# Moving fp4 decoding and a weight cast, and filling twelve TensorE waits with zero products, in an eight-stage transformer kernel

## The diff under test

Six things are done. Layer 0's attention decodes tile 2 behind the first two maxima and the turned probabilities, no longer around them, and later tiles move back accordingly; steps 2 and 3 of tile 6 go to the fp4 stage, where the extra steps begin two iterations sooner. The remainder of the first half of the norm's features is taken from PSUM and no longer from the SBUF copy. The last three copies of ScalarE in layer 2's linear attention become a function that runs in the next stage, behind the rounding of the first head weights. `keep_busy` is called in more waits, and more often in two of those that had it. Nothing else is changed.

```diff
@@ class Norm: remainder
-        if self.keep and k == 0:
-            return V.tensor_tensor(rest, self.features_out[:, 0, :], top, ALU.subtract)
         if self.scale is None:
             return V.tensor_tensor(rest, c.ps[:, k, :], top, ALU.subtract)
@@ l0_attention: VectorE
-            decode(nc, dve, c, 2, 0, 2)
...
             maximum(0)
-            decode(nc, dve, c, 2, 2, 3)
             maximum(1)
             keep_turned(0)
-            decode(nc, dve, c, 2, 3, 4)
-            decode(nc, dve, c, 3, 0, 1)
             keep_turned(1)
-            decode(nc, dve, c, 3, 1, 4)
+            decode(nc, dve, c, 2)
             maximum(2)
             maximum(3)
-            decode(nc, dve, c, 4)
+            decode(nc, dve, c, 3)
+            decode(nc, dve, c, 4, 0, 1)
             keep_mixed(0)
+            decode(nc, dve, c, 4, 1, 2)
             add(0)
             add(1)
             keep_turned(2)
             keep_turned(3)
+            decode(nc, dve, c, 4, 2, 4)
             decode(nc, dve, c, 5)
-            decode(nc, dve, c, 6)
+            decode(nc, dve, c, 6, 0, 2)
             keep_mixed(1)
@@ ffn_stage: TensorE
             if last:
-                keep_busy(nc, c, 6, 24)
+                keep_busy(nc, c, 6, 32)
+            if residual is not None:
+                keep_busy(nc, c, 2, 11)
             norm.tensor(pe, wait=False)
@@ ffn_stage: VectorE, fp4
-                    if 3 <= j < 7:
-                        decode_step(nc, dve, c, 7, j - 3)
+                    if 1 <= j < 7:
+                        decode_step(nc, dve, c, 6 + (j + 1) // 4, (j + 1) % 4)
@@ small_head_attention: TensorE (norm is None in layer 3 alone)
+            if norm is None:
+                keep_busy(nc, c, 5, 29)
             stack(0)
             stack(1)
             for p in range(AHEAD):
                 plain_scores(p)
+                if norm is None and p + 2 == 8:
+                    keep_busy(nc, c, 5, 7)
@@ l2_linear_attention: TensorE
                 last.then_inc(out_done.sem, 1)
+            keep_busy(nc, c, 0, 9)
             pe.wait_ge(out_kept.sem, out_kept.at(4))
@@ l2_linear_attention: ScalarE
+        def finish(act):
             act.wait_ge(back.sem, back.at(1))
             nc.scalar.activation(mixedT[:, 0, :], ps[:, 4, :], ACT.Identity, scale=c.gate[:, 2:3])\
                 .then_inc(back_act.sem, 1)
             for half in range(2):
                 act.wait_ge(seen.sem, seen.at(half + 1))
                 nc.scalar.copy(flat(c.x[:])[:, half * 2 * D:(half + 1) * 2 * D], ps[:, 6 + half, :]).then_inc(added.sem, 1)
+        c.finish_l2x = finish
@@ l2_self_attention: TensorE
-            norm.tensor(pe)
+            keep_busy(nc, c, SC, 20)
+            norm.tensor(pe, wait=False)
+            keep_busy(nc, c, SC, 8)
+            norm.ready(pe)
...
+            keep_busy(nc, c, SC, 5)
             project(H - 1, (H - 1) % 4, True)
@@ l2_self_attention: ScalarE
             top_qkv(0, 0, 16)
+            c.finish_l2x(act)
             norm.scalar(act)
@@ l3_queries: TensorE
-            norm.tensor(pe)
+            keep_busy(nc, c, 2, 13)
+            norm.tensor(pe, wait=False)
+            keep_busy(nc, c, 2, 3)
+            norm.ready(pe)
@@ l3_output: TensorE
-            keep_busy(nc, c, 2, 10)
+            keep_busy(nc, c, 2, 14)
...
+            keep_busy(nc, c, 6, 8)
             pe.wait_ge(reduced.sem, reduced.at(1))
```

## What the kernel has to compute

```python
x = x + tanh(g_xattn[0]) * L0_xattn(layernorm(x), ctx, ctx, wq, wk, wv, wo)      # one head of 256
x = x + tanh(g_ffn[0])   * L0_ffn(layernorm(x), nvfp4 gate/up/down, scales)      # 2048 wide, 4-bit weights
x = x + tanh(g_xattn[1]) * L1_xattn(layernorm(x), ctx, ctx)                      # 16 heads of 16, causal
x = x + tanh(g_ffn[1])   * L1_ffn(layernorm(x), ...)                             # 8 experts, top 2, and a shared one
x = x + tanh(g_xattn[2]) * L2_xattn(layernorm(x), ctx, ctx, mask, ...)           # linear attention, 64 features
x = x + tanh(g_ffn[2])   * L2_ffn(layernorm(x), ...)   # rmsnorm, self-attention of 16 heads x 128, 16 experts top 6
x = x + tanh(g_xattn[3]) * L3_xattn(layernorm(x), ctx, ctx, ...)                 # sign-binarized projections, quantised
x = x + tanh(g_ffn[3])   * L3_ffn(layernorm(x), ...)                             # 8 experts, top 2

def dequant_nvfp4(W_packed, scales, block=32):
    idx = stack([W_packed & 15, W_packed >> 4 & 15], -1).reshape(N, -1)
    return (NVFP4_LUT[idx].reshape(N, K // block, block) * scales[:, :, None]).reshape(N, K)
```

## Baseline

| what | before |
|---|---|
| median of three runs | 871.81 us (869.64 to 875.18) |
| the profiled execution | 875.8 us, span 874.0 us |
| mean granted TensorE clock | 0.969 |
| TensorE busy | 790.8 us (90%) |
| VectorE busy | 544.0 us (62%) |
| ScalarE busy | 313.6 us (36%) |
| GpSimd busy | 239.2 us (27%) |

### One profiled run, no edit

How to read it: one execution, slowest core, us unless ns; L and a number is a source line. 1 busy time by engine, 2 the same in 40 slices (tenths; PEclk the granted TensorE clock), 3 DMA queues, 4 the chain that set the end, 5 groups by cost and what they waited for, 6 DMA issues and landing times.

```text
span 874.0 us, 13507 instructions
## 1 busy us (share of the span) xinstructions
PE 790.8 (90%) x4742; PEld 585.9 (67%) x4742; DVE 544.0 (62%) x1172; ACT 313.6 (36%) x544; POOL 239.2 (27%) x148
## 2 busy tenths in 40 slices
PE   8689999999899999489999997999998599878998
PEld 4366888454578866378888885788886233346887
DVE  5877654577587562236565556695555578566854
ACT  1125443655533202233433433333331266613331
POOL 3504441300244334222222220244441100014441
PEclk9799999999999999889999999899999899998999
DMA  9701456000222003521111000222312000002220
GB/s 330 188 0 46 76 85 83 1 2 3 99 88 88 25 1 55 175 78 49 49 49 48 12 0 16 94 78 86 89 54 73 0 2 3 1 12 85 73 72 25
DMA packets 23138, 52.33 MB, mean 60 GB/s; under 512 B 3251, under 2 KB 7731, under 8 KB 23091
## 3 DMA queue, kind: packets, MB, share of 16 engines
q1 hardware_dynamic: 23091, 51.71, 21.6%
HBM read 49.01 MB, written 2.49 MB: 59 GB/s over the span
## 4 chain that ended last, share of the span: by engine, by line
PE 75%; DVE 12%; issue 4%; ACT 3%; POOL 3%; DMA 1%; SPq 1%; DVEq 0%; POOLq 0%; ACTq 0%
PE ps L1019 21%; PE ps L1030 11%; PE ps L2005 3%; PE ps L1968 3%; PE ps L1994 3%; PE ps L1395 2%; PE ps L1446 2%; PE ps L1921 2%; PE ps L1383 2%; PE ps L1922 2%; PE ps L1923 2%; PE ps L1705 2%; PE ps L1426 2%; PE ps L1710 2%; PE ps L1003 1%
## 5 line engine op out<-in xcount | busy, mean ns | idle before, releaser
L2047 POOL TENSOR_TENSOR l2a_w_rest<-l2a_w,l2a_w_top 128x1536 fp32r<-128x1536 f32 (+1 forms) x16 | 37.9, 2369 | 145.1 <-ACT l2a_w_top L2073 117.0
L336 POOL TENSOR_TENSOR norm_rstd<-norm_var,minus_half 128x4 f32<-128x4 f32 (+1 forms) x10 | 11.3, 1127 | 236.0 <-DVE norm_var L385 215.9
L1140 POOL TENSOR_TENSOR l2f_w_rest<-slots,l2f_w_top 128x768 fp32r<-128x768 f32 x25 | 48.2, 1932 | 67.3 <-ACT l2f_w_top L1070 54.2
L1535 DVE TENSOR_REDUCE l3x_top<-ps 128x1 f32<-128x512 f32 x64 | 43.4, 689 | 16.5 <-PE ps L1395 16.3
L1535 DVE TENSOR_REDUCE l1x_top<-ps 128x1 f32<-128x384 f32 x64 | 39.0, 622 | 16.2 <-PE ps L1399 16.1
L2157 DVE COPY l_kT<-ps 128x384 f32<-128x384 f32 x32 | 16.3, 552 | 42.7 <-PE ps L1980 42.7
L1140 POOL TENSOR_TENSOR l3f_w_rest<-slots,l3f_w_top 128x768 fp32r<-128x768 f32 x16 | 30.6, 1920 | 38.8 <-ACT l3f_w_top L1070 32.9
L1140 POOL TENSOR_TENSOR l0f_w_rest<-slots,l0f_w_top 128x768 fp32r<-128x768 f32 x16 | 30.7, 1924 | 38.3 <-ACT l0f_w_top L1070 36.8
L1019 PE MATMUL ps<-h_top,l2f_w_top 128*128 128x512 f32 x100 | 39.8, 398 | 0.3 <-POOL l2f_w_rest L1140 0.3
L1019 PE MATMUL ps<-h_top,l2f_w_rest 128*128 128x512 f32 x100 | 39.6, 396 | 0.0
L1019 PE MATMUL ps<-h_rest,l2f_w_top 128*128 128x512 f32 x100 | 39.4, 394 | 0.0
(11 more groups left out here) (450 smaller groups left out, 2450.1 us busy)
## 6 DMA issues: line engine op xcount, KB each, us to landing
slots<-in_moe_w SPq DMA_DIRECT2D x55, 384.0 KB, 3.1
l2a_w<-in_l2a_w SPq DMA_DIRECT2D x8, 768.0 KB, 4.3
k_stack<-in_fp_w SPq DMA_DIRECT2D x8, 384.0 KB, 12.3
k_stack<-l0x_k_bounce SPq DMA_DIRECT2D x12, 256.0 KB
l2a_w<-in_l2a_w SPq DMA_DIRECT2D x8, 256.0 KB, 3.2
z<-in_fp_s SPq DMA_DIRECT2D x4, 384.0 KB
k_stack<-in_fp_s SPq DMA_DIRECT2D x4, 384.0 KB
l0x_k_bounce<-l0x_k_parts SPq DMA_DIRECT2D x3, 512.0 KB, 5.0
```

The source lines that it names most:

```text
L1140: nc.gpsimd.tensor_tensor(w_rest[:, slot, :], slots[:, slot, :], w_top[:, slot, :], ALU.subtract)\
L1535: V.tensor_reduce(top[:, 2 * b + half, h:h + 1], ps[:, bank, 0:width], AX.X, ALU.max)\
L2047: nc.gpsimd.tensor_tensor(w_rest[:, slot, lo:hi], w[:, slot, lo:hi], w_top[:, slot, lo:hi], ALU.subtract).then_inc(cut.sem, 2)
```

## Measured

Change in run time: -2.2%.

| what | before | after |
|---|---|---|
| median | 872.20 us (four runs, 869.64 to 875.18) | 853.03 us (four runs, 850.83 to 854.06) |
| ratio after/before | | 0.9776, 95% interval 0.9751 to 0.9800 |
| the profiled execution, its span | 875.8, 874.0 us | 850.83, 849.0 us |
| mean granted TensorE clock | 0.969 | 0.998 |
| TensorE, VectorE, ScalarE, GpSimd busy | 790.8, 544.0, 313.6, 239.2 us | 799.8, 534.0, 313.4, 238.5 us |

The kernel became 19.2 us faster by the medians. The two profiled executions differ by 25.0 us: that of before is among the slowest of its kernel and that of after the fastest.

A forecast was written before the change was run, and what follows sets the result against it. TensorE is busy 90% of the span, so gains lie only where it waits or runs at half clock. Terms 9 - 1 + 7 + 2.5 + 1.5 + 3 + 1 + 1 = 24 us, less 3: 851 us, range 843 to 860.

The forecast's parts named there:

- the loss in the fp4 stage: Two more decode steps among the first fp4 iterations, where VectorE's operations are also stretched: 1 us lost.
- the gain in layer 3's experts: Remainder from PSUM costs 0.69 instead of 2.27 us, and slow first products get back their clock: 3 us.
- the deduction at the end: Whole kernel: 3 us taken off the summed gain, since some will be lost in the next wait.
- Decoding beside the key split: Layer 0's attention: decode moved behind the first two maxima, second turn some 6.5 us sooner, half clock gone: 9 us.
- the half clock cost in this stage: Layer 0's attention: TensorE no longer at 0.50 clock after the second turn, worth 2.5 of the 9 us.
- The early cast and the zeros of the self-attention: Layer 2: first weights' rounding and subtraction fit ahead of the norm's root, 5 us; zeros keep the clock, 2 more.
- the placing of the linear attention: Layer 2's linear attention: placing among the other waits to gain, 1 us.
- layer 2's experts: Placing takes 5.06 us where sixteen full-speed products take about 3.5; with the transposes ahead, 2.5 us gained.
- layer 3's queries: Layer 3's queries take 5.14 us against 3.6: 1.5 us gained.
- layer 3's stacking: Stacking waits for GpSimd; only the slow products behind that wait gain, 1 us, perhaps nothing.
- The strongest way to end slower: Zeros overrun waits; stretched decode steps hold early fp4 iterations, 2 to 3 us in each of six: 886 us.

## Review

### Why the prediction was right, and where its steps missed

The prediction was 851 us, between 843 and 860, and the kernel takes 853.03. The waits and the stretches at half clock that it named were there, and most of them went as it said. Three steps missed: the loss in the fp4 stage did not show, the gain in layer 3's experts was sized at four times what the change can be shown to give, and the deduction at the end had the wrong reason. That the total came out within 2 us owes something to luck, as told below.

**The main cause.** The gain of 19.2 us has three parts of like size. With the decoding alone put back the kernel takes 860.28 us, with the first weights' rounding alone put back 860.69, and without the added zeros 861.83, all against 853.03: 7.3, 7.7 and 8.8 us. By the ratios to the kernel before that ran beside each, the parts are 6.2, 7.8 and 8.0. They add up to 23.8 (22.0 by the ratios), more than the whole. Why is argued and not shown: two of them meet in the same wait ahead of self-attention (a stretch that became 8.2 us shorter, where putting back the rounding alone costs 4.9 and taking out the zeros alone 4.1), and medians of four runs scatter (those of the kernel after spread over 3.2 us).

**Decoding beside the key split, forecast 9 us.** TensorE's second group of transposes in layer 0's attention starts at 28.64 us instead of 36.00. The two traces differ by 8.9 us up to the fp4 stage, but 0.9 of it is an earlier start (the input landed at 4.33 us instead of 4.70, and the first features were copied at 9.89 instead of 10.77), so the move gave 8.0, and 7.3 by the run that put it back. Why the steps were slow was shown apart: with GpSimd's split held back, the first two steps of tile 2 took 0.55 and 0.96 us in their old places instead of 3.96 and 2.52. The maxima, which read PSUM, took 0.96 us beside GpSimd or not. The Trainium skill, page GPSIMD Engine Reference, section Specifications, says that GpSimd shares its SBUF interfaces with VectorE and that they contend where a VectorE instruction runs in a two-port mode or has two SBUF inputs. The trace agrees for the step with two SBUF inputs (2.52 us instead of 0.96); the step with one was stretched too (3.96 instead of 0.56), and the trace does not tell in which mode it ran. What the half clock cost in this stage was forecast at 2.5 us; zeros in its two waits, with the decoding left in place, shortened the stage by 3.3, though the whole kernel did not become measurably faster by them (872.30 us against 872.56).

**The fp4 stage, forecast 1 us worse.** This step failed. It was sized by the stretched first operations there, but the two added decode steps took 0.95 and 0.55 us. From the start of this stage to layer 1's first stacking it takes 89.2 to 90.0 us in four traces with the added steps and 88.9 to 89.6 in four without, so a loss of up to 1 us is neither seen nor excluded. Among that stage's products TensorE waited 1.9 us in the trace of the kernel before and 1.4 in that of the kernel after, each time for GpSimd and never for VectorE.

**The early cast and the zeros of the self-attention, forecast 5 and 2 us; the placing of the linear attention, 1.** The root on GpSimd now starts at 353.96, right behind its input, instead of behind 3.42 us of weight remainder; the first products take 0.23 us instead of 0.43 each. The traces give 8.2 us for this whole stretch, 8 forecast. Part of that agreement is luck. The stretch takes 37.3 us in the trace of the kernel before, but 35.7 and 35.6 in the traces of two runs that change only layer 0's attention (the zeros in its waits, and GpSimd's split held back). In those two the linear attention's placing ran at full clock with no zeros added. Against them the gain is 6.5 us.

**The half clock elsewhere.** Between the two traces layer 2's experts gained 2.7 us (forecast 2.5), layer 3's queries 1.4 (1.5), and layer 3's stacking 1.6 (1). The first is again not the same in each execution. With zeros in layer 0's waits alone, the placing ahead of layer 2's experts ran at full clock without any zeros in front of it, and the clock fell behind it:

```profile
543.56 3.45 PE ps L153 x16
...
557.43 4.59 PE ps L1023 x12
```

The same twelve products take 3.04 us in the kernel after. What holds over more traces is the sum: from self-attention's first scores to layer 3's query bias it takes 295.7 to 296.9 us in four traces without the new zeros and 291.9 to 293.4 in four with them, 2.3 to 5.0 us less, where 4 were forecast. Layer 3's stacking had been doubted, since a wait for GpSimd remained between the last zeros and the products. In the kernel after TensorE idles 2.25 us there, and the products behind still run at full speed (0.65 us for three); in the kernel before, after an idle time of 1.85 us, the first two groups of three took 1.41 and 1.28. The Trainium skill, page TensorE: Matmul & The Clock Gate, Part 1, holds that the throttled clock is the default and that activity releases it; the runs with and without zeros agree, with 0.50 granted over self-attention's first products without them and 1.00 with them.

**Layer 3's experts, forecast 3 us.** The term was mis-sized: 0.7 us is shown to be the change's. The remainder fell from 2.34 to 0.65 us as forecast, but the copy behind it moved into GpSimd's way and rose from 0.17 to 1.12 us; so 0.7 us was left of 1.65. GpSimd's subtraction of weights beside it ended at 769.90 us, and the copy with it at 769.9; with the remainder read from SBUF again, GpSimd ended at 773.70 and the remainder 0.5 us behind. The path thus hangs on the end of GpSimd's operation, whichever VectorE operation meets it. The other 1.4 us between the two traces is a fall of the clock that the trace of the kernel after happened to escape. The first 24 products behind the router took, in this order, in the kernel before, in the kernel after, with only the weight cast put back, and without the new zeros:

```profile
796.00 7.26 PE ps L1019 x24
772.40 5.71 PE ps L1018 x24
778.00 7.25 PE ps L1018 x24
783.65 5.71 PE ps L1016 x24
```

With the cast put back all the zeros stand, and the products are slow; without the zeros they are fast. The runs with the decoding or the remainder put back, zeros in place, are slow too (7.26 and 7.25 us). So these zeros do not decide it.

**Three us taken off for what the next wait would swallow.** This was the wrong reason for a right amount. Between the two traces nothing was swallowed: 25.0 us against a sum of 24. The medians differ by 19.2, because the profiled executions lie on opposite sides of their medians: 875.8 us against 872.20, and 850.83 against 853.03. Of those 5.8 us, 3.9 can be placed: 0.9 is the earlier start, 1.6 the slower placing of the linear attention in the trace of before, and 1.4 the clock in layer 3's experts. So the terms summed to the right size for one lucky pair of executions and were about 5 us too large for the medians. A part of the scatter is the clock: it drops to 0.50 for 3 to 7 us in the experts of layer 1, 2 or 3 in some executions and not in others, and a drop costs up to 2 us. In the run with zeros in layer 0's waits such a drop from 238 to 244 us cost 2.0 us. Why the drop comes in one execution and not in the next stays open; the timed runs have no trace of it, only their mean clock, 0.994 to 0.998 in the kernel after.

The strongest way to end slower, zeros that overrun their waits and decode steps stretched in each early fp4 iteration, did not come: the zeros ended before the work they stood ahead of, or close to it.

### What to carry to other kernels

Before moving VectorE's filler work, look at what GpSimd does at that time: the same four integer steps cost 3.0 us alone and 12.3 beside its tensor operations, and a step that meets it ends only behind GpSimd's operation. Such steps may stand there only where no one waits for VectorE; putting GpSimd's work elsewhere only moved the loss. Work that an in-order engine can do before a wait (a cast, its remainder) belongs ahead of that wait, once its data have landed. Zeros in a wait pay if their number fits that wait; when a wait grew by 5 us, they ran out, the clock fell, and the eight behind the wait took 3.09 us and delayed the first product by 0.35 at most. A difference between two profiled executions should be set beside the scatter of each before it is taken for the gain, stretch by stretch: the traces of experiments that change other places of the kernel serve as repeats.

### What the runs showed of the hardware

- A VectorE step that meets GpSimd's work ends a fixed time behind the end of GpSimd's operation, as if it waited for it. In the kernel before GpSimd's operations end at 26.03, 28.19 and 32.92 us and the three stretched decode steps beside them at 26.44, 29.00 and 33.74: 0.41 us behind for the step with one SBUF input, 0.81 and 0.82 for the two with two. With the decoding put back, and with the split held back so that it met tile 4, the same distances came out within 0.01 us. So a stretched step costs what is left of GpSimd's operation and not a factor.
- GpSimd loses time too, but not beside each step. Beside a decode step with one SBUF input its subtraction kept its 4.07 us. Beside the steps with two SBUF inputs its cast took 2.10 us instead of 1.89 and its last subtraction 4.65 instead of 4.07. Holding the split back gave the same pairs (4.07, 2.10 and 4.64 us). GpSimd's two subtractions in the kernel before:

```profile
21.96 4.07 POOL L1241 TENSOR_TENSOR l0x_k_rest<-ctxT,l0x_k_parts 128x2048 f32<-128x2048 f32 x1
...
28.27 4.65 POOL L1243 TENSOR_TENSOR l0x_k_parts<-l0x_k_rest,l0x_k_parts 128x2048 bf16<-128x2048 f32 x1
```

- Taking a contended operation off GpSimd's way can move the stretch to the next one on VectorE, even a copy of 128 x 4 elements: 0.17 us became 1.12.
- The granted clock can fall to 0.50 while TensorE is busy: in layer 1's experts of the kernel after, 2.00 of 2 us were busy from 230 us on, behind a stretch with 1.20 of 2, and the clock was 0.50 from 232:

```profile
228.00:230.00 2.00, 1.20 (x7) 1.00 0.00 0
230.00:232.00 2.00, 2.00 (x17) 0.87 0.64 194
232.00:234.00 2.00, 2.00 (x6) 0.50 0.77 195
```

There it cost next to nothing (the stretch around it became 0.3 us longer). Such a fall in layer 1's experts stands in seven of the eight traces of this case; only that of the kernel before has none.

- GpSimd's pause of 7.0 us in layer 3, between the cast and the subtraction of its part of the queries, is the same in both kernels (7.02 and 7.08 us), and no run looked into it.
